# A 64-wide level of a block inverse, written to the two halves of the partitions in turn

**Profiler page.** How to read it: one execution, slowest core, us unless ns; L and a number is a source line. 1 busy time by engine, 2 the same in 40 slices (tenths; PEclk the granted TensorE clock), 3 DMA queues, 4 the chain that set the end, 5 groups by cost and what they waited for, 6 DMA issues and landing times. The chain is left out here.

```text
span 4439.1 us, 180073 instructions
## 1 busy us (share of the span) xinstructions
PE 4124.4 (93%) x76786; PEld 2578.2 (58%) x76786; DVE 3216.0 (72%) x5520; ACT 2271.0 (51%) x5547; POOL 882.2 (20%) x1800
## 2 busy tenths in 40 slices
PE   7999999999999999999999999857878768999999
PEld 4676776777777767767677676623333334444443
DVE  4888888888888888888888888569999981222211
ACT  4666666666666666666666666434344331111110
POOL 1323232333323233332323233100000000000000
PEclk9999999999999999999999999878889888999999
DMA  2212221221212212121212212142333223000000
GB/s 74 68 59 64 63 66 60 62 67 56 75 52 71 64 59 73 57 69 59 69 59 66 64 59 68 38 133 68 99 85 96 76 73 142 10 19 29 0 19 10
DMA packets 133579, 277.33 MB, mean 62 GB/s; under 512 B 20860, under 2 KB 62352, under 8 KB 129328
## 3 DMA queue, kind: packets, MB, share of 16 engines
q1 hardware_dynamic: 132640, 265.61, 19.3%
q10 hardware_dynamic: 144, 0.20, 0.0%
HBM read 235.09 MB, written 30.67 MB: 60 GB/s over the span
## 5 line engine op out<-in xcount | busy, mean ns | idle before, releaser
L414 PE MATMUL a_pb<-a_x_t,a_w_qkv 128*128 128x512 f32 x1536 | 835.9, 636 | 17.2 <-DMA a_x_t<-in_x_t 8.7
L1293 DVE TENSOR_TENSOR a_nq<-a_nq,a_tot 128x512 f32<-128x512 f32 (+1 forms) x768 | 492.5, 683 | 121.7 <-PE a_pb L437 81.2
L1255 DVE SCALAR_TENSOR_TENSOR a_acc<-a_pb,a_taps,a_acc 128x511 f32<-128x511 f32 (+2 forms) x576 | 425.2, 738 | 41.9 <-ACT a_acc L848 12.9
L1985 PE MATMUL m_p_y<-m_h,m_ident 128*128 128x512 f32 x512 | 283.7, 706 | 121.5 <-DVE m_h L2183 121.5
L437 PEld LDWEIGHTS a_pb<-a_nq,a_ks 128*32 128x32 f32 x20480 | 212.4, 110 | 172.7 <-issue 145.3
L2451 PE MATMUL f_pb<-f_x_t,f_w_gu 128*128 128x512 f32 x704 | 308.0, 592 | 0.0
L414 PEld LDWEIGHTS a_pb<-a_x_t,a_w_qkv 128*128 128x128 f32 x1536 | 239.0, 190 | 99.8 <-issue 67.8
L2505 ACT ACTIVATE f_gate<-f_pb 128x512 f32<-128x512 f32 x132 | 78.8, 597 | 410.6 <-PE f_pb L2451 274.3
L2177 DVE TENSOR_TENSOR_SCAN m_h<-m_da,m_h 128x2048 f32<-128x2048 f32 x64 | 283.2, 4424 | 6.5 <-ACT m_da L2106 1.0
L1657 POOL COPY a_apt<-a_apt_fine 32x256 f32<-32x256 f32 x256 | 100.5, 393 | 907.8 <-DVE a_apt_fine L1311 882.3
L1985 PEld LDWEIGHTS m_p_y<-m_h,m_ident 128*128 128x128 f32 x512 | 112.3, 227 | 283.9 <-DVE m_h L2183 148.7
(11 more groups left out here) (295 smaller groups left out, 8973.8 us busy)
## 6 DMA issues: line engine op xcount, KB each, us to landing
a_rows<-rows SPq DMA_DIRECT2D x192, 512.0 KB, 3.8
a_amp_sums<-amp_sums SPq DMA_DIRECT2D x64, 508.0 KB, 3.7
attn_o<-a_o_t SPq DMA_DIRECT2D x64, 256.0 KB, 2.5
m_b_rows<-ssm_bc SPq DMA_DIRECT2D x64, 256.0 KB, 3.7
m_c_rows<-ssm_bc SPq DMA_DIRECT2D x64, 256.0 KB, 4.5
m_o_t<-attn_o SPq DMA_DIRECT2D x16, 1024.0 KB, 8.5
a_w_qkv<-in_w_qkv SPq DMA_DIRECT2D x48, 256.0 KB, 2.9
f_w_gu<-in_w_gu SPq DMA_DIRECT2D x3, 1536.0 KB, 18.7
```

What stands on the lines that cost most here:

```text
L414: mm = nc.tensor.matmul(pb[:, V_BANK if i == P_V else KQ_BANK], w_qkv[:, i, k], x_t[:, k, b * T:(b + 1) * T], start=(k == 0), stop=(k == D ...
L1255: last = nc.vector.scalar_tensor_tensor(acc[:, i, d:T], src[:, 0:T - d], taps[:, i, 3 - d:4 - d], acc[:, i, d:T], ALU.mult, ALU.add)
L1293: last = nc.vector.tensor_tensor(part, part, spread(blocks, list(part.shape)), ALU.mult)
L1985: nc.tensor.matmul(p_y[:, et], ident[:], h[:, (b * DS + n) % 3, et], start=(n == 0), stop=(n == DS - 1), skip_group_check=True).then_inc(s ...
```

**Timings so far.**

| what | value |
|---|---|
| median of three runs | 4435.1 us |
| the profiled execution, and its span | 4440.9 us, 4439.1 us |
| TensorE matmul, busy share of the span | 93% |
| VectorE | 72% |
| ScalarE | 51% |
| GpSimd | 20% |
| mean granted clock of TensorE | 0.965 |

**Reference program.**

```python
def step(S, inp):
    qt, kt, vt, bt, gt = inp
    Sd = S * gt[..., None]
    v_pred = jnp.einsum('bhk,bhkv->bhv', kt, Sd)
    S_new = Sd + jnp.einsum('bhk,bhv->bhkv', kt * bt[..., None], vt - v_pred)
    ot = jnp.einsum('bhk,bhkv->bhv', qt, S_new)
    return (S_new, ot)
...
o_fast = delta_rule(qs, k_unit, v, beta_fast, decay_fast)
o_slow = delta_rule(qs, k_unit, v, beta_slow, decay_slow)
o = lam[..., None] * o_fast + (1.0 - lam[..., None]) * o_slow
```

**Patch.** At the 64-wide level the eight pairs used to write one half of the partitions: the products to partitions 0 to 63 of two banks, the w sums to 64 to 127 and the y sums to 0 to 63 of one bank. Now the pairs of one rate write one half and those of the other rate the other half, and the order goes slow, fast, slow, fast. The products take one bank, the w and y sums half a bank each. As both rates no longer share their partitions, each of ScalarE's four copies out of the accumulators becomes two, one for each rate. The products at level 6 now use bank 0 alone, so the wait for the 32-wide copies (bank 1) moves from level 6 to level 1 of the next unit.

```diff
-        wy64_psum = pb[:, INV].rearrange("p (i t) -> p i t", i=PAIRS)
-        p64_psum = pb[0:P // 2, 0:2].rearrange("p n (i k t) -> p (n i) k t", k=2, t=P // 2)
+        p64_psum = pb[:, 0].rearrange("p (c k t) -> p c k t", c=TT, k=2)
+        w64_psum = pb[:, INV, 0:TT * P // 2].rearrange("p (c t) -> p c t", c=TT)
+        y64_psum = pb[:, INV, TT * P // 2:TT * P].rearrange("p (c t) -> p c t", c=TT)
...
+        def half_of(rate):
+            return slice(rate * P // 2, (rate + 1) * P // 2)
+
+        def pairs_of(rate):
+            return slice(rate * TT, (rate + 1) * TT)
...
+                    if level == 1:
+                        need(pe, kept_32, s.due(0, 1, 0))
+                    n2, hs = s.ring(0, 2), 1 << level
                     if level == 6:
-                        pe.wait_ge(kept_32, s.due(0, 1, 1))
-                    n2, hs = s.ring(0, 2), 1 << level
+                        for c in range(TT):
+                            for rate in (SLOW, FAST):
+                                mm = nc.tensor.matmul(p64_psum[half_of(rate), c], ks[:, n2, rate, c * P:c * P + P // 2],
+                                                      nq[:, n2, rate, :, c * P + P // 2:(c + 1) * P],
+                                                      start=True, stop=True, tile_position=(0, rate * P // 2))
+                        mm.then_inc(product, 1)
+                        return
...
-                        else:
-                            mm = nc.tensor.matmul(p64_psum[:, i], ks[:, n2, rate, c * P:c * P + P // 2],
-                                                  nq[:, n2, rate, :, c * P + P // 2:(c + 1) * P], start=True, stop=True)
...
-                    for i in range(PAIRS):
-                        mm = nc.tensor.matmul(wy64_psum[P // 2:P, i], apt_64[:, i], x_half[:, i],
-                                              start=True, stop=True, tile_position=(0, P // 2))
+                    for c in range(TT):
+                        for rate in (SLOW, FAST):
+                            mm = nc.tensor.matmul(w64_psum[half_of(1 - rate), c], apt_64[:, rate * TT + c],
+                                                  x_half[:, rate * TT + c], start=True, stop=True,
+                                                  tile_position=(0, (1 - rate) * P // 2))
                     mm.then_inc(w_sum, 1)
...
-                    for i in range(PAIRS):
-                        mm = nc.tensor.matmul(wy64_psum[0:P // 2, i], w_64[P // 2:P, i],
-                                              y_inv[P // 2:P, s.ring(0, 2), i, P // 2:P],
-                                              start=True, stop=True, tile_position=(P // 2, 0))
+                    for c in range(TT):
+                        for rate in (SLOW, FAST):
+                            i = rate * TT + c
+                            mm = nc.tensor.matmul(y64_psum[half_of(rate), c], w_64[P // 2:P, i],
+                                                  y_inv[P // 2:P, s.ring(0, 2), i, P // 2:P], start=True, stop=True,
+                                                  tile_position=(P // 2, rate * P // 2))
                     mm.then_inc(y64_sum, 1)
...
-                        nc.scalar.copy(w_64[P // 2:P], wy64_psum[P // 2:P]).then_inc(w_ready, 1)
+                        for rate in (SLOW, FAST):
+                            last = nc.scalar.copy(w_64[P // 2:P, pairs_of(rate)], w64_psum[half_of(1 - rate)])
+                        last.then_inc(w_ready, 1)
...
-                    nc.scalar.copy(apt_64[:], p64_psum[:, :, NEG_K])
-                    nc.scalar.copy(apt[0:P // 2, s.ring(0, 2), :, P // 2:P], p64_psum[:, :, QUERY]).then_inc(kept_64, 1)
+                    for rate in (SLOW, FAST):
+                        nc.scalar.copy(apt_64[:, pairs_of(rate)], p64_psum[half_of(rate), :, NEG_K])
+                    for rate in (SLOW, FAST):
+                        last = nc.scalar.copy(apt[0:P // 2, s.ring(0, 2), pairs_of(rate), P // 2:P],
+                                              p64_psum[half_of(rate), :, QUERY])
+                    last.then_inc(kept_64, 1)
...
-                    nc.scalar.copy(y_inv[0:P // 2, s.ring(0, 2), :, P // 2:P], wy64_psum[0:P // 2]).then_inc(y64_ready, 1)
+                    for rate in (SLOW, FAST):
+                        last = nc.scalar.copy(y_inv[0:P // 2, s.ring(0, 2), pairs_of(rate), P // 2:P],
+                                              y64_psum[half_of(rate)])
+                    last.then_inc(y64_ready, 1)
```

More of the change, by code:

```diff
@@ L439, in products @@
                                                       start=True, stop=True, tile_position=(0, g * BW))
-                        elif level == FINE:
+                        else:
                             for pair in range(2):
```

**Forecast.** The prediction took TensorE to bound the attention stage: 0.88 + 0.58 + 0.59 = 2.05 us saved per unit, 131 us over 64 units. Counting three quarters, about 100 us, it forecast 4335 us, range 4285 to 4400 us.

**Outcome.** Change in run time: -0.98%.

The changed kernel takes 4393.11 us, the median of five runs (4391.24 to 4410.57), against 4443.83 us for the kernel before beside it. The ratio is 0.9902, 95% interval 0.988 to 0.9925: faster. By the ratio it is about 44 us (the two medians lie 51 us apart), where 100 us were forecast.

A forecast was written before the change was run, and what follows sets the result against it.

The forecast's parts named there:

- TensorE sets the pace: In the attention stage TensorE was taken as the bound: busy 986 us of 1000, against VectorE's 853 and ScalarE's 662.
- Three quarters of the saving comes through: Of the 131 us saved on TensorE over 64 units, three quarters was counted as time: about 100 us off.
- The warning in the prediction: In the attention stage VectorE, at 85% busy, leaves little room; given as a reason not to take the whole 131 us.
- The overlap of the halves: At the 64-wide level, sums fall to about 34 ns a record and products to about 68 ns: 2.05 us per unit.
- The model's 34 ns: Line 443's 64-column products, already alternating between two column groups, cost 34 ns each (736 records); the sums should match them.
- The copies: ScalarE's four 64x512 copies become eight of 64x256: about 0.64 us more per unit, a little of it returning as waiting.
- The other side: Halves don't overlap at 64 columns and longer copies lie on the chain: about 4476 us; slower by over 0.3%: 0.04.

**Why the prediction was right in its direction and wrong in its size.**

**Main cause.** The change made TensorE's work 1.75 us per unit shorter, but a unit (one head of one sequence, 64 in all) only got 0.59 us shorter (43.34 to 42.75 us), 4443.83 to 4393.11 us in all, because in the stretch in which two of the three groups of matmuls lie VectorE had a row of work as long as TensorE's. The products of the 64-wide level brought the gain: they stand ahead of the last sum of the finer levels (the x sum), for whose result VectorE waited, and its wait fell from 1.21 to 0.56 us per unit. The w and y sums of the 64-wide level stand beside ten microseconds of VectorE's work in a row, and what they alone save TensorE spends waiting for VectorE. Shown by four kernels: with the products alone changed the ratio to the kernel before was 0.9943, with the sums alone 0.9999; with two taps of a convolution taken out of VectorE's row 0.996; and with that and the sums 0.9875.

**The step that failed is "TensorE sets the pace".** It was read from 986 us of busy TensorE in 1000 us, beside 853 us of VectorE. But the matmul records overlap and their ends are modelled, and though TensorE hardly waited before the change (0.67 us idle in a unit of 43.34), its row in the stretch of the sums was hardly longer than VectorE's: in one traced unit VectorE's ended at 1439.68 us and TensorE's at 1440.08. Once TensorE's work got shorter, it waited (1.61 us idle per unit). The reading that was at hand: TensorE's weight loads were busy for 702 of the same 1000 us, less than VectorE. The Trainium skill, in Perfetto Trace Analysis, section Identifying the Most-Contended Engine, says that matmul busy share is a poor measure of how near TensorE is to its limit, and names the busy share of weight loads as one to use instead; for VectorE occupancy is fair. By that measure VectorE (853 us) is more contended here than TensorE (702 us). The runs agree in half: TensorE's work cut by 0.9 us per unit, in the sums, moved the time by 0.01%, but VectorE's work cut by 1.6 us per unit took off only 0.4%. Neither engine alone set the pace of this stretch.

**"Three quarters of the saving comes through" failed.** A discount on the whole took three groups of matmuls for alike, where each has its own place in the row of waits. A third came through (0.59 of 1.75 us): about half or more of the products' 0.88 us (0.43 us with the products alone) and, with the sums alone, nothing of the sums'. The warning in the prediction, that VectorE at 85% leaves little room, was the right one and was given too little weight. Filling TensorE's new wait with a quarter of a projection fits this: the kernel wasn't faster (0.9935 against 0.9902), and the wait moved on to the next place where TensorE needs VectorE (19.3 to 38.8 us in 2400 us). That 4393 us still lies inside the range of 4285 to 4400 us is luck as far as the reasoning goes: it gave no reason why the sums should bring so little.

**The overlap of the halves: right, somewhat oversized.** The products were to fall to 68 ns a record and did (from 123). The sums were to fall to 34 ns and fell to 43 and 44 (from 70 and 71). A group of 16 records of 0.22 us each takes 0.68 us in the timeline; (0.68 - 0.22)/15 is 31 ns from start to start, so the pace is about the one forecast, but the last record's length is not halved. The model's 34 ns came from groups of 32 records, over which that length is spread more thinly. The Trainium skill, in TensorEngine Tiling (Array Packing), section Theoretical Speedup, gives up to 2x for a dimension of 64 or less; here it was 1.8x for the products and 1.6x for the sums.

**The copies: their length right, the waiting behind them not seen.** Two copies of 64x256 take 0.73 us where one of 64x512 took 0.58, 0.6 us per unit for the four. A little of it was to come back as waiting; in the trace TensorE waits for none of them. With the copies split alone and the matmuls as before the kernel had a ratio of 1.0001, but there the pairs read the same partitions and took 0.64 us, so only 0.22 us per unit were tried. At full length the sums' two copies were in the kernel with VectorE's row made shorter, where the sums gained 40 us.

**The other side did not happen:** the halves do overlap (123 to 68 ns a record for the products), and TensorE doesn't wait for the copies.

**What stays open.** The whole change has a ratio of 0.9902 (0.988 to 0.9925) and the products alone one of 0.9943 (0.9922 to 0.9964). The difference of 0.004, some 18 us, is a little more than the noise of both explains (0.003), so the sums may add something once the products are shorter. Against it, the whole change with a quarter of a projection moved had 0.9935, next to the products alone. In the traces the difference, 0.16 us per unit, equals a longer wait for rows from memory with the products alone. Whether the sums add to the products' gain was not settled.

**What to carry to other kernels.**

When two engines feed each other in program order, look for the stretches in which each works without a wait, and ask of every operation that a change makes shorter whether it lies ahead of a wait of the other engine or beside its row of work. Here, with the sums alone, the second counted for nothing, and what came of the products (0.59 us per unit) stayed below the wait ahead of which they stood (1.21 us). When two rows are equally long, make both shorter: here either alone gave 0 to 0.4%, and both 1.25%.

**What the runs showed of the hardware.**

Two float32 matmuls on different 64-column halves of the array overlap nearly fully: 68 ns a record for 128 columns against 123 ns one after the other, and 31 ns from start to start for 64 columns ((0.68 - 0.22)/15; 61 ns before, (1.14 - 0.22)/15).

A copy of 64x512 out of the accumulators split in two costs ScalarE about 150 ns more when the two copies read different halves of the partitions (2 x 366 - 582 ns), in each of the four places. When both read the same partitions, the second begins before the first has ended, and the pair costs only 50 to 60 ns more (0.64 against 0.58 us for the w copies).

The transfers of the same rows kept VectorE waiting for 3.4 us in the trace of the changed kernel and for 19.4 us in that of the kernel with the sums alone (2400 us of each; 0.06 and 0.35 us per unit, so up to 19 us of the whole). Whether the kernels or the single executions make this difference is not shown, as each kernel has one trace. So a difference of 0.3% between two kernels can't be read from one trace each.
